# V's last block behind the bias blocks' turns, and V's bias as a TensorE pass

## The edit

Block 3 of V is claimed, made and evicted after the four `BD` turns instead of after the last group, and ScalarE evicts it after `BD` 0 and 2 and ahead of the first exponential. Each block of V starts with one pass of a row of ones against V's bias (1 partition by 128, and 1 by 512), ahead of its four passes. GpSimd's four additions and their semaphore go; the first head's product waits for block 3's eviction instead.

```diff
@@ ring_order
-        for b in range(NB):
-            if c == min(b * NB + NB - 1 + AHEAD, NI - 1):
+        for b in range(NB - 1):
+            if c == b * NB + NB - 1 + AHEAD:
                 add("V", (b,), "A")
     for b in range(NB):
         add("BD", (b,), "AD"[b % 2])
+    add("V", (NB - 1,), "A")
@@ gpsimd
             pool.engine_nop().then_inc(count_built, 1)
-            pool.wait_ge(loads["bv0"], 16)
-            for b in range(NB):
-                wait_emptied(pool, ("V", b))
-                pool.tensor_tensor(VB[:, b, :], VB[:, b, :], vec[:, slot["bv0"], :], ALU.add).then_inc(values_ready, 1)
@@ scalar
             def take_value(c):
-                if c >= 0 and c % NB == NB - 1:
+                if 0 <= c < NI - NB and c % NB == NB - 1:
                     evac(("V", c // NB), VB[:, c // NB, :])
...
             for b in range(0, NB, 2):
                 evac(("BD", b), B_DS[:, b, :])
+            evac(("V", NB - 1), VB[:, NB - 1, :])
@@ tensor
             def value_pass(c):
                 b, k = c // NB, c % NB
                 t = claim(("V", b)) if k == 0 else bank_of(("V", b))
-                last = nc.tensor.matmul(t[:, :], cols(XT, k, b), WA[:, 2, k, :], start=(k == 0), stop=(k == NB - 1))
+                if k == 0:
+                    nc.tensor.matmul(t[:, :], ones_row[:, :], vec[0:1, slot["bv0"], :], start=True, stop=False)
+                last = nc.tensor.matmul(t[:, :], cols(XT, k, b), WA[:, 2, k, :], start=False, stop=(k == NB - 1))
                 if k == NB - 1:
                     last.then_inc(ring_full, 1)
 
+            pe.wait_ge(loads["bv0"], 16)
+            pe.wait_ge(consts, 4)
             for c in range(AHEAD):
                 beside(c)
...
                     if c < NI - NB:
                         value_pass(c)
-                for c in range(NI - NB, NI):
-                    value_pass(c)
...
             for b in range(NB):
                 turn(("BD", b), lambda k: cols(W_SD, k, b))
+            for c in range(NI - NB, NI):
+                value_pass(c)
...
                 if g == 0:
-                    pe.wait_ge(values_ready, NB)
+                    wait_emptied(pe, ("V", NB - 1))
```

More of the change, by code:

```diff
@@ L338, in gnn_program @@
         x_ready = sem("x_ready")
-        values_ready = sem("values_ready")
         resid_ready = sem("resid_ready")
@@ L1387, in _ @@
                         beside(c + AHEAD)
-                    value_pass(c)
+                    if c < NI - NB:
+                        value_pass(c)
                 with pe.Fori(0, NWIN) as w:
```

## What the kernel has to compute

```python
bias = jnp.full((n, n), NEG, dtype=x.dtype)
bias = bias.at[diag, diag].set(0.0)
bias = bias.at[dst, src].set(edge_weight.astype(x.dtype))
qkv = x @ Wqkv.T + bqkv
q, k, v = jnp.split(qkv, 3, axis=-1)
...
scores = jnp.einsum('hnd,hmd->hnm', q, k) / np.sqrt(HEAD_DIM)
scores = scores + bias[None, :, :]
attn = jax.nn.softmax(scores, axis=-1)
out = jnp.einsum('hnm,hmd->hnd', attn, v)
```

## The kernel as it stood

| | |
|---|---|
| time, median of 3 runs | 502.38 us (502.19 to 504.08) |
| the profiled execution, its own time | 503.89 us |
| span of its trace | 502.2 us |
| TensorE (PE) busy | 449.2 us (89%) |
| VectorE (DVE) busy | 310.1 us (62%) |
| ScalarE (ACT) busy | 177.5 us (35%) |
| GpSimd (POOL) busy | 153.2 us (31%) |
| chain that ended last, by engine | PE 63%, DVE 27%, ACT 4%, issue 4% |
| granted TensorE clock, mean | 0.967 of full |
| one ScalarE eviction, 128x512 | 591 ns |

### Profiler output for the unedited kernel

How to read it: one execution, slowest core, us unless ns; L and a number is a source line. 1 busy time by engine, 2 the same in 40 slices (tenths; PEclk the granted TensorE clock), 3 DMA queues, 4 the chain that set the end, 5 groups by cost and what they waited for, 6 DMA issues and landing times.

```text
span 502.2 us, 7056 instructions
## 1 busy us (share of the span) xinstructions
PE 449.2 (89%) x2313; PEld 265.8 (53%) x2313; DVE 310.1 (62%) x654; ACT 177.5 (35%) x353; POOL 153.2 (31%) x166
## 2 busy tenths in 40 slices
PE   5999988886889999989999998788887999999995
PEld 2532354444569995434444456655643886443442
DVE  7789999888496794794134103779998300356115
ACT  3489467643286723122101123332423231012010
POOL 5099643433500070321006300654516200012000
PEclk9999999998679999989999999989999899999998
DMA  7700000000260045630500200000004000000002
GB/s 258 282 0 1 1 3 1 1 4 2 88 250 0 3 137 199 219 116 0 148 0 0 85 0 0 1 0 1 1 1 168 1 0 0 1 0 0 0 1 84
DMA packets 13602, 25.82 MB, mean 51 GB/s; under 512 B 896, under 2 KB 1280, under 8 KB 13568
## 3 DMA queue, kind: packets, MB, share of 16 engines
q1 hardware_dynamic: 13568, 25.38, 14.5%
HBM read 24.33 MB, written 1.05 MB: 51 GB/s over the span
## 4 chain that ended last, share of the span: by engine, by line
PE 63%; DVE 27%; ACT 4%; issue 4%; DVEq 1%; DMA 0%; SPq 0%; ACTq 0%
PE ring L1240 31%; PE banks L1418 6%; PE ring L1246 4%; DVE G L1191 4%; DVE G L1185 4%; DVE G L1202 3%; PE banks L1530 3%; DVE HH L908 3%; PE ring L1530 3%; PE ring L1342 2%; PE ring L1278 2%; PE ring L1365 2%; PE ring L1514 2%; PE ring L1329 2%; DVE W_SD L938 2%
## 5 line engine op out<-in xcount | busy, mean ns | idle before, releaser
L1240 PE MATMUL ring<-G,WA 128*128 128x512 f32 x160 | 71.9, 605 | 3.1 <-ACT WA L593 2.5
L523 POOL TENSOR_TENSOR RB<-X,vec 128x512 f32<-128x512 f32 x16 | 21.1, 1324 | 151.1 <-DVE X L1082 111.8
L1240 PEld LDWEIGHTS ring<-G,WA 128*128 128x128 f32 x160 | 30.4, 194 | 39.5 <-issue 36.8
L1086 DVE TENSOR_TENSOR HH<-ring,RB 128x512 f32<-128x512 f32 x14 | 9.6, 685 | 54.7 <-PE ring L1240 54.7
L473 POOL TENSOR_TENSOR A_SD<-A_SD,HH 128x96 f32 x64 | 27.4, 428 | 45.8 <-ACT HH L647 37.8
L607 ACT ACTIVATE sd<-mv,eps 128x1 f32<-128x1 f32 x32 | 9.4, 295 | 86.9 <-DVE mv L1062 86.9
L1185 DVE TENSOR_REDUCE G<-ring 128x256 f32<-128x2048 f32 x8 | 18.3, 2292 | 30.2 <-PE ring L1514 30.0
L593 ACT ACTIVATE WA<-ring 128x512 f32<-128x512 f32 x40 | 23.2, 591 | 35.5 <-PE ring L1246 35.5
L557 POOL TENSOR_TENSOR G<-G 128x1024 f32<-128x1024 f32 x7 | 16.5, 2354 | 54.1 <-ACT G L725 35.9
L908 DVE TENSOR_REDUCE HH<-banks 128x6 f32<-128x768 f32 x32 | 28.4, 951 | 1.9 <-PE banks L1322 1.7
L1418 PE MATMUL banks<-VB,WA 128*128 128x64 f32 x256 | 29.5, 274 | 0.0
(11 more groups left out here) (210 smaller groups left out, 959.3 us busy)
## 6 DMA issues: line engine op xcount, KB each, us to landing
WA<-in_wqkv SPq DMA_DIRECT2D x2, 1024.0 KB, 8.5
WB<-in_wo SPq DMA_DIRECT2D x2, 1024.0 KB, 6.7
WC<-in_w SPq DMA_DIRECT2D x2, 1024.0 KB, 7.7
G<-in_w SPq DMA_DIRECT2D x1, 2048.0 KB, 10.9
G<-in_w SPq DMA_DIRECT2D x2, 1024.0 KB, 6.7
WA<-in_xT SPq DMA_DIRECT2D x4, 256.0 KB, 4.8
WA<-in_wqkv SPq DMA_DIRECT2D x4, 256.0 KB, 4.9
vec<-in_g SPq DMA_DIRECT2D x4, 256.0 KB, 8.6
```

The lines of the kernel that those rows point to most:

```text
L523: pool.tensor_tensor(out_, x_, vec[:, slot[vector], :], ALU.add).then_inc(resid_ready, 1)
L1240: last = nc.tensor.matmul(t[:, :], lhs(k), rhs_(k), start=(k == 0), stop=(k == n_k - 1))
```

## On the chip

New time over old: 1.0081, so slower.

| | before | after |
|---|---|---|
| time, median | 502.28 us (4 runs, 501.34 to 504.08) | 506.07 us (4 runs, 505.70 to 507.67) |
| ratio after/before | | 1.0081, 95% interval 1.0055 to 1.0107 |
| the profiled execution, its own time | 503.89 us | 507.67 us |
| span of its trace | 502.2 us | 505.9 us |
| last window of W_SD folded | 133.39 | 133.21 |

The change made the kernel about 3.8 us slower in this series. Runs of one kernel spread over up to 5 us, so single runs are not compared here, only medians with their intervals, and stages of the traces.

What follows compares the result with a forecast made beforehand. The prediction took TensorE's bias passes in the loop, and block 3 with its eviction before the exponentials at the joint, to bound the kernel: 502.4 + 2.2 + 2.0 = 506.6. It predicted 506.4 us, range 502.5 to 510.0.

Steps and rivals of the forecast that it cites:

- that case: At the joint behind the loop: clock stays low through block 3, ten records of 0.86 us add 4 us, near 510.
- the delay: From head 0's product on: TensorE has no idle time, so about 2.0 us of lateness is kept.
- 2.2 + 2.0: Edge loop's bias passes: 2.2 us of 2.6 reach the end; joint before head 0's product: about 2.0 us later.

Runs made afterwards that it cites:

- the second series: The changed kernel run again as it is, for a second trace: 504.39 us (10 runs), ratio to before 1.0045.

## Looking back

### Why the prediction was right in its sum and wrong in its terms

The main cause: behind the edge loop, ScalarE's first exponentials stand behind the eviction of V's block 3, and block 3's ten TensorE records (two of its bias pass, eight of its four passes) run almost wholly at 1.2 GHz. Changed, the way from the last fold of W_SD to head 0's product takes 20.0 and 20.1 us in two traces; before it took 14.4 us. Of these 5.6 us the order of the work makes 1.1: with block 3 moved and no bias pass the way takes 15.5 us. A bias pass in front of block 3 makes 1.3 more: with one over all 128 partitions it takes 16.8. The last 3.2 come when that pass has one partition, as in the change, and the clock rises 6 us later: block 3's other eight records took 6.57 us instead of 3.74, which is 2.8, and the pass itself is 0.4 dearer. Two more traces bear this out. With block 3's bias pass behind its four passes the clock was up before block 3 began, and the way took 15.8 us. With block 3 evicted by VectorE, so that the exponentials did not wait, it took 15.7 us, and from block 3's end to the product 4.9 us instead of 7.8 (its clock also rose earlier, which is 1.6 of the 4.3 us). All of this is read from single traces; the medians of these variants, 502.64 to 504.94 us against 506.07 and 504.39, do not part the terms.

The kernel before had a low stretch of its own in this place, from 141.3 to 148.0 us, which made its last turns of exponentials about 0.6 us longer. So the 5.6 us are not the loss against a kernel at the full clock, but against this trace.

1. *The three bias passes in the loop cost 2.2 us: wrong.* They cost nothing. The loop ended at 133.21 instead of 133.39, and at 133.35 in the kernel that has only the bias passes. I had read the clearing of W_SD that follows a group on the timeline (VectorE's, ahead of the group's addition) as that group's own. It belongs to an earlier one: in the changed kernel VectorE starts clearings at 82.29, 83.24 and 84.19 although TensorE starts no group from 81.5 to 83.47. VectorE was busy 32.6 of the 36 us between 60 and 96 us in both kernels, and TensorE's busy time rose from 31.3 to 32.8 us there, at the cost of its own waits.
2. *The bias blocks' turns start near 133.6 and take 3.8 us at the low clock, ending near 137.4: right.* They started at 133.29 and took 3.68 us.
3. *Block 3's ten records take 4.3 us at the full clock, the exponentials start near 142.2, the product near 150: mis-sized.* The mechanism held, since ScalarE idled 8.75 us before block 3's eviction. The records took 8.6 us (136.89 to 145.46), because the clock stayed at 0.50 until 144.7 us; the exponentials started at 145.99, the product at 153.24. I had named that case beside the forecast and priced it at 4 us more. With block 3's bias pass over 128 partitions my numbers nearly came out: exponentials at 142.64, product at 149.89.
4. *Exponentials without gaps, about 7.0 us, and one more to the product: right on the gaps, 0.7 us too long.* From the first exponential to the product it took 7.25 us (145.99 to 153.24), where it had been 9.07. Only 1.2 of these 1.8 us are the gaps; 0.6 are the low clock of the kernel before.
5. *TensorE keeps the delay to the end: wrong by 1.7 us.* It did so up to 223 us (5.3 us late at the second layer's first product). TensorE does idle there, for 2.48 us. Behind it the clock had fallen before and did not fall after, and eight records took 3.70 us instead of 5.40.
6. *GpSimd's removed additions were off the path: not quite.* Head 0's product, which waits for them, starts long after, but the last one ran beside VectorE's first extreme, which took 1.25 us with it and 0.69 without it, and ScalarE's first exponential followed straight behind: 0.6 us that the removal gives back in the kernel with the bias passes alone. In the changed kernel VectorE is ahead by then, as forecast, so that it gains nothing.

So 4.2 us were forecast as 2.2 + 2.0, and in the traced pair 3.7 us came as -0.2 + 5.6 - 1.7. That the sum fits is luck: 2.4 us too many in the loop stand against 3.6 too few at the joint, and a clock drop that did not come at 228 us took off the rest. That drop is in four of the eight traces, with the same idle time ahead of it in all.

Why the clock rose so late: in the three traces with a one-partition pass in the stretch between the turns and the rise, it rose 11.4, 11.6 and 8.7 us after the turns began, though TensorE's records had no gap of more than half a microsecond. In three traces without one there it rose 5.5 us after (same pass, 128 partitions), 4.6 us (no pass) and 3.2 us (pass moved to the end). In two traces in which the clock had fallen in the same microsecond, the 121st, and the turns began at 133.29 and 133.43, it rose in the 145th microsecond with the pass and in the 139th without any. The other two traces, in which block 3 is ahead of the turns, fit: TensorE was full from about 130.6 us in both, and the clock rose at 134.4 without a bias pass and at 135.9 with it. Counted from the first record behind the one-partition pass, the rise took 5.8, 6.0, 3.1 and 3.2 us, about what the traces without it took from the start of the full stretch (3.2 to 5.5 us). This speaks for the one-partition pass as what delays the rise.

It isn't settled, as the moment of the rise also moves without it (3.2 to 5.5 us behind the same turns) and eight traces are few. The whole times do not settle it either: 503.32 us with 128 partitions lies below 506.07 and 504.39, but its interval (1.0005 to 1.0047) overlaps that of the second series (1.0019 to 1.0070), and with the pass moved to the end the median is 504.15 us, though its traced joint is 4.3 us shorter. The Trainium skill, in "TensorE: Matmul & The Clock Gate", section "What's actually happening", says that the throttled state is the default which activity releases, and that the activity is watched over windows that don't start with the kernel, so that the transition moves from run to run. The traces agree on the moving: 3.2 to 5.5 us behind the same turns.

One partition doesn't make a pass cheaper. In the changed kernel's trace the bias pass's two records took 1.12 us in the loop beside 1.13 us for two records over 128 partitions. The Trainium skill, in "TensorE: Matmul & The Clock Gate", section "LDWEIGHTS (loading the stationary operand)", says that the time of a weight load goes by its columns, not by its rows; the trace agrees, with a median of 184 ns for one partition and 192 ns for 128. At the joint, at the low clock, the one-partition pass was even the dearer one: from its first record to the first record behind it 2.00 us, against 1.71 with 128 partitions. Behind it the next weight load began only with its own matmul, at 138.89; behind the pass over 128 partitions it began while that pass ran, at 137.51.

What stays open: what holds the clock down behind the turns, as said. Also, the kernel with the bias passes alone is slower by 2.2 us in its median, while its traced joint is only 1.3 us longer. The rest may lie in clock drops of untraced runs; no trace shows it. And the two series of the changed kernel differ by 1.7 us in their medians.

### What to carry to other kernels

Before moving work out of one engine's wait, look at which queue it lands in: here the bias blocks' turns began 2.7 us earlier, but ScalarE's exponentials stood behind the moved block's eviction. Price each stretch behind an idle or thinly used TensorE at both clock levels, and see which engine waits for it if the low one lasts; here block 3's records took 8.6 us where 4.3 were forecast. An agreement of the sum proves no term: read each stage off the trace. A clearing or copy that follows a product closely on the timeline need not be that product's own; count how many are in flight before adding a cost to the chain.

### What the runs showed of the hardware

- TensorE had records without a gap longer than 0.5 us from 133.29 us on, and its granted clock stayed at 0.50 until 144.7 us; a second trace of the same kernel shows the same from 131.63 to 143.3 us.
- Behind the same idle time of 2.48 us the clock fell in four traces (eight records in 5.36 to 5.40 us) and not in four others (3.70 us). With unchanged instructions, the way from head 0's product to the end took 350.3, 352.7 or 354.4 us in different traces.
- Ahead of the turns, the clock fell to 0.50 at about 121 us with TensorE in use, at 33% of the microsecond in which it fell and 42% of the one before.
- A VectorE instruction over 128x512 took 1.25 us beside a GpSimd addition of that size, and 0.69 us without one.
